# Group-norm setup of a conv, scan, attention and expert block: averaging matrix on GpSimd, convolution taps spread by TensorE, images three and four loaded behind the weights

**Trace summary.** How to read it: one execution, slowest core, us unless ns; L and a number is a source line. 1 busy time by engine, 2 the same in 40 slices (tenths; PEclk the granted TensorE clock), 3 DMA queues, 4 the chain that set the end, 5 groups by cost and what they waited for, 6 DMA issues and landing times.

```text
span 317.8 us, 3664 instructions
## 1 busy us (share of the span) xinstructions
PE 267.6 (84%) x1079; PEld 124.2 (39%) x1079; DVE 231.9 (73%) x502; ACT 186.4 (59%) x322; POOL 16.1 (5%) x18
## 2 busy tenths in 40 slices
PE   4698998897859999788999997989999689992596
PEld 3443433342333224445332454543235255222464
DVE  7554499962447998888989989798999968006461
ACT  1628982984297384886645769747492465651160
POOL 7000120000200000002000000200000000000000
PEclk9999999999779999999999999999999979996579
DMA  6200000000000000000000000000000000000000
GB/s 193 33 0 3 0 0 0 0 1 0 0 1 2 0 0 3 0 0 3 33 1 0 0 0 0 0 0 33 2 0 0 1 0 2 34 0 2 0 0 33
DMA packets 4343, 3.02 MB, mean 10 GB/s; under 512 B 2276, under 2 KB 3432, under 8 KB 4328
## 3 DMA queue, kind: packets, MB, share of 16 engines
q1 hardware_dynamic: 4328, 2.84, 3.0%
HBM read 1.79 MB, written 1.05 MB: 9 GB/s over the span
## 4 chain that ended last, share of the span: by engine, by line
PE 51%; DVE 24%; ACT 17%; issue 6%; DVEq 0%; POOL 0%; ACTq 0%; POOLq 0%
PE pA L541 8%; PE pC L737 7%; PE pC L588 5%; PE pB L668 4%; PE pD L727 4%; PE pD L728 3%; PE pD L772 3%; PE pB L697 3%; PE pC L762 2%; PE pB L541 2%; DVE ln_p L1120 2%; PE pC L596 2%; PE pB L713 2%; ACT db L346 2%; PE pC L800 2%
## 5 line engine op out<-in xcount | busy, mean ns | idle before, releaser
L420 ACT ACTIVATE probs<-pD 128x512 f32<-128x512 f32 x64 | 37.6, 593 | 35.9 <-PE pD L728 35.5
L737 PE MATMUL pC<-probs,v 128*64 128x512 f32 x128 | 34.5, 616 | 1.3 <-issue 0.6
L727 PE MATMUL pD<-keys_hl 128*128 128x512 f16 x64 | 24.6, 384 | 1.6 <-ACT probs L420 1.6
L728 PE MATMUL pD<-keys_lh,keys_hl 128*128 128x512 f16 x64 | 24.3, 379 | 0.0
L588 PE MATMUL pC<-xpad,wconv_pair 128*128 128x512 f32 x48 | 22.0, 608 | 0.2
L772 PE MATMUL pD<-ident,xpad 128*128 128x128 f32 x128 | 19.5, 301 | 2.7 <-issue 2.4
L1197 DVE TENSOR_TENSOR xpad<-xpad,gate 128x512 f32<-128x512 f32 x32 | 20.0, 685 | 0.4 <-PE pD L772 0.2
L772 PEld LDWEIGHTS pD<-ident,xpad 128*128 128x128 f32 x128 | 15.4, 153 | 12.3 <-issue 11.5
L443 ACT ACTIVATE probs<-pD 128x512 f32<-128x512 f32 x32 | 17.7, 593 | 4.1 <-PE pD L772 4.0
L281 POOL TENSOR_TENSOR bcp_t<-hs 16x1024 f32<-16x1024 f32 x4 | 10.0, 2508 | 189.0 <-DVE x L1089 157.2
L727 PEld LDWEIGHTS pD<-keys_hl 128*128 128x128 f16 x64 | 6.2, 97 | 28.7 <-ACT probs L420 18.0
(11 more groups left out here) (216 smaller groups left out, 558.2 us busy)
## 6 DMA issues: line engine op xcount, KB each, us to landing
x_tok<-in_x_dram SPq DMA_DIRECT2D x4, 256.0 KB, 3.7
out_dram<-x SPq DMA_DIRECT2D x3, 256.0 KB, 2.0
out_dram<-x SPq DMA_DIRECT2D x2, 128.0 KB, 1.7
hs<-in_L_conv_conv_w_dram SPq DMA_DIRECT2D x2, 96.0 KB
hs<-in_L_conv_conv_w_dram SPq DMA_DIRECT2D x1, 192.0 KB
w_in<-in_L_conv_w_in_dram SPq DMA_DIRECT2D x2, 64.0 KB
expert<-in_L_ffn_expert_w_dram SPq DMA_DIRECT2D x2, 64.0 KB
bias_blk<-in_L_ffn_expert_b_dram SPq DMA_DIRECT2D x8, 2.0 KB
```

The lines of the kernel that those rows point to most:

```text
L420: act.activation(probs[:, m, half(hh)], pD[:, half(u % 2)], ACT.Exp, scale=KEY_SCALE ** -2, accum_out=o_s[:, m, hh:hh + 1]).then_inc(s["pr ...
L727: pe.matmul(bank, own, keys_hl[:, half(hh)], start=True, stop=False)
L728: pe.matmul(bank, own, keys_lh[:, half(hh)], start=False, stop=True).then_inc(s["sc_made"], 1)
L737: last = pe.matmul(pC[hh * C:hh * C + C, 0:HALF], v1[:, m, 0:C], probs[:, m, half(hh)], start=m == 0, stop=m == J - 1)
```

**Old kernel.**

| what | value |
|---|---|
| median of three runs | 320.57 us (318.96 to 326.11) |
| the profiled execution's own time | 319.54 us |
| its span | 317.8 us |
| busy in the span: PE, DVE, ACT, POOL | 84%, 73%, 59%, 5% |
| the four loads of `x` (256 KB each): issued | 0.95 to 2.76 us, median 3.7 us to landing |
| `w_in` and taps issued | 2.80 to 5.97 us |
| image 0 turned by TensorE | 3.66 to 5.55 us |
| image 2 turned | 11.04 to 12.96 us |
| first sums of the group norm | start at 9.50 and 10.74 us, TensorE waits 0.87 us before the second |
| image 0 normalised: lower half by DVE, upper by ACT | both from 12.69 us, for 0.81 and 1.25 us |
| sums of the second group norm start | 24.93 us |
| granted TensorE clock to 60 us | 1.00 |

**Computes.**

```python
# x: (4, 32, 32, 64) float32, four images of 1024 tokens with 64 channels
def reference(x, ...):
    x = x + conv_scan(_gn(x))          # group norm: 32 groups of 2 channels, per image
    t = to_tokens(x)
    t = t + attention(_ln_t(t))        # softmax(t t^T) t inside each image
    t = t + experts(_ln_t(t))          # 8 experts, the best two of each token
    return from_tokens(t, x)

def conv_scan(x):                      # d_inner 128, d_state 16
    xc, z = split(x @ w_in, 2)
    xc = depthwise_conv3x3(xc, conv_w) + conv_b      # conv_w: (3, 3, 1, 128)
    xa = silu(xc)
    dts, Bp, Cp = split(xa @ w_xproj)
    y = four_direction_selective_scan(xa, softplus(dts @ w_dt + b_dt), -exp(A_log), Bp, Cp, D)
    return (layernorm(y) * ln_w + ln_b) * silu(z) @ w_out
```

**Patch.** GpSimd builds `pair_mean` with a fill and two selects, ahead of its clearing of `xpad`; VectorE built it from the identity with three operations. The taps are loaded once, as one row of 1152 numbers on one partition (three broadcasting loads before), and three matmuls with a row of ones spread them into PSUM, between the two sums of the first group norm; VectorE makes the two `wconv` tiles from there, the first one between the variance and the wait for ScalarE's root. Loads of images 2 and 3 are issued after the weights. Image 3 is turned after `front_pairs(0)`, ScalarE copies it later, and `front_pairs(0)` waits for two weights rather than six.

```diff
--- before.py
+++ after.py
@@ -93,6 +93,8 @@
         gbias = sb("gbias", [C, B])
         probs = sb("probs", [P, J, L])
         xraw = probs[:, 0:B, :]
+        cw_row = probs[0:1, B:B + 2, :].rearrange("p a b -> p (a b)")[:, 0:9 * DI]
+        ones_row = probs[0:1, B + 2, 0:DI]
         xpad = sb("xpad", [P, B, HP, WP])
         xa = sb("xa", [DI, B, L])
         zs = sb("zs", [DI, B, L])
@@ -107,7 +109,6 @@
         db = big("db")
         bu = [big(f"bu{k}") for k in range(4)]
         hs = [big(f"hs{k}") for k in range(4)]
-        cw_pair, cw_last = (hs[1][:, i * 3 * DI:(i + 1) * 3 * DI].rearrange("p (a d) -> p a d", a=3) for i in range(2))
         bcp_t = big("bcp_t")

         b16, c16, bcp = (tile[0:NS, :] for tile in (hs[2], hs[3], bcp_t))
@@ -176,7 +177,8 @@
             sc_made probs_ready att_made oT_ready o_made x3_vec n3_ready t2_made xT2_ready lg_made gate_vec gate_d
             gate_e gate_ready gateT_made gateT_ready xg_ready xgT_made xgT_ready sum_made yT_ready
             moe_made half_done x_done stored
-            x_turned q_turned g_turned live_delta live_w live_bc live_decay live_vec live_clear live_sum norm_vec""".split()
+            x_turned q_turned g_turned live_delta live_w live_bc live_decay live_vec live_clear live_sum norm_vec
+            cw_loaded ones_made cw_spread""".split()
         s = {n: sem(n) for n in names}
         x_loaded = [sem(f"x_loaded{b}") for b in range(B)]
         block = ctx.enter_context(nc.Block())
@@ -189,7 +191,7 @@
         UNIT_ORDER = [(0, 0), (1, 0), (0, 1), (1, 1)] + [(m, hh) for m in range(2, J) for hh in range(2)]
         UNITS = len(UNIT_ORDER)

-        W_LOADS = 16 * 13
+        W_LOADS = 16 * 10
         MOE_LOADS = 16 * (5 + J)
         N_CONSTS = 6

@@ -213,25 +215,35 @@

         def half(hh):
             return slice(hh * HALF, hh * HALF + HALF)
+
+        def group_mean_of(part):
+            first, end = GN_PARTS[part]
+            return pB[0:C, first:end] if part else pA[0:C, first:end]
+
+        def group_var_of(part):
+            first, end = GN_PARTS[part]
+            return pB[0:C, HALF + first:HALF + end] if part else pA[0:C, HALF + first:HALF + end]


         @block.sync
         def _(sp):
             sp.sem_inc(s["stored"], 16)
             sp.sem_inc(s["x_done"], 1)
-            for b in range(B):
+            def load_image(b):
                 sp.dma_start(x_tok[:, b, :, :], x_v[:, b, :, :]).then_inc(x_loaded[b], 16)
+
+            load_image(0)
+            load_image(1)
+            sp.dma_start(cw_row, conv_w.rearrange("a k (o i) d -> (o i) (a k d)", o=1)).then_inc(s["cw_loaded"], 16)
             for part in range(2):
                 sp.dma_start(w_in2[part * C:part * C + C, :], w_in).then_inc(s["w_loaded"], 16)
-            for part in range(2):
-                sp.dma_start(cw_pair[part * C:part * C + C, :, :],
-                             conv_w[:, part, 0, :].partition_broadcast(C)).then_inc(s["w_loaded"], 16)
-            sp.dma_start(cw_last, conv_w[:, 2, 0, :].partition_broadcast(P)).then_inc(s["w_loaded"], 16)
             sp.dma_start(wxp[:], w_xproj).then_inc(s["w_loaded"], 16)
             sp.dma_start(wdt[:], w_dt).then_inc(s["w_loaded"], 16)
             for i, v in enumerate((conv_b, b_dt, D_param, ln_w, ln_b)):
                 sp.dma_start(cols[:, i:i + 1], v.rearrange("(p a) -> p a", a=1)).then_inc(s["w_loaded"], 16)
             sp.dma_start(alog[:], A_log).then_inc(s["w_loaded"], 16)
+            load_image(2)
+            load_image(3)
             sp.dma_start(wout[:], w_out).then_inc(s["moe_loaded"], 16)
             sp.dma_start(router[:], router_w).then_inc(s["moe_loaded"], 16)
             sp.dma_start(router_bias[:], router_b.partition_broadcast(P)).then_inc(s["moe_loaded"], 16)
@@ -264,6 +276,14 @@
             pool.wait_ge(s["ident_made"], 1)
             pool.affine_select(out=ident[:], in_=ident[:], compare_op=ALU.not_equal, fill=1.0, base=0,
                                pattern=[[-1, P]], channel_multiplier=1).then_inc(s["ident_made"], 1)
+            pool.memset(ones_row, 1.0).then_inc(s["ones_made"], 1)
+            pool.memset(pair_mean[:], 0.0).then_inc(s["pair_vec"], 1)
+            for t in range(2):
+                pool.wait_ge(s["pair_vec"], t + 1)
+                pool.affine_select(out=pair_mean[:].rearrange("p (g t) -> p g t", t=2),
+                                   in_=pair_mean[:].rearrange("p (g t) -> p g t", t=2), compare_op=ALU.not_equal,
+                                   fill=0.5, base=-t, pattern=[[-2, C // 2], [0, 2]],
+                                   channel_multiplier=1).then_inc(s["pair_vec"], 1)
             pool.memset(xpad[:], 0.0).then_inc(s["pads_zeroed"], 1)
             pool.memset(w_bc[:], 0.0).then_inc(s["consts_made"], 1)
             pool.memset(mean_d[:], 1.0 / DI).then_inc(s["consts_made"], 1)
@@ -316,12 +336,12 @@
             group_norm(0)
             ahead(0)
             channel_rows(2)
-            channel_rows(3)
-
+
+            act.wait_ge(s["setup_pe"], 1)
+            act.activation(wxT[:], pA[0:DTR, 0:DI], ACT.Copy).then_inc(s["setup_act"], 1)
             act.wait_ge(s["a_clipped"], 1)
             act.activation(a_exp[:], a_clip[:], ACT.Exp).then_inc(s["a_exped"], 1)
-            act.wait_ge(s["setup_pe"], 1)
-            act.activation(wxT[:], pA[0:DTR, 0:DI], ACT.Copy).then_inc(s["setup_act"], 1)
+            channel_rows(3)
             act.wait_ge(s["setup_pe"], 2)
             act.activation(w_delta[:], pA[:, 0:DI], ACT.Copy).then_inc(s["setup_act"], 1)
             def front(b):
@@ -551,28 +571,35 @@

             def group_sums(part):
                 first, end = GN_PARTS[part]
-                sums = (pA, pB)[part]
                 pe.wait_ge(s["pair_vec"], 3)
                 pe.wait_ge(s["gn_vec"], 10 * part + 1)
-                pe.matmul(sums[0:C, first:end], pair_mean[:], gmean[:, first:end],
+                pe.matmul(group_mean_of(part), pair_mean[:], gmean[:, first:end],
                           start=True, stop=True).then_inc(s["gn_sum"], 1)
+                if part == 0:
+                    conv_rows()
                 pe.wait_ge(s["gn_vec"], 10 * part + 5)
-                pe.matmul(sums[0:C, HALF + first:HALF + end], pair_mean[:], gdev2[:, first:end],
+                pe.matmul(group_var_of(part), pair_mean[:], gdev2[:, first:end],
                           start=True, stop=True).then_inc(s["gn_sum"], 1)
+
+            def conv_rows():
+                taps = cw_row.rearrange("p (a k d) -> p a k d", a=3, k=3)
+                pe.wait_ge(s["ones_made"], 1)
+                pe.wait_ge(s["cw_loaded"], 16)
+                for k in range(2):
+                    pe.matmul(pC[k * C:k * C + C, 0:3 * DI], ones_row[:, 0:C], taps[:, :, k, :], start=True, stop=True)
+                pe.matmul(pC[:, HALF:HALF + 3 * DI], ones_row, taps[:, :, 2, :],
+                          start=True, stop=True).then_inc(s["cw_spread"], 1)

             channel_rows(0)
             channel_rows(1)
             pe.wait_ge(s["xraw_made"], 1)
             group_sums(0)
             channel_rows(2)
-            pe.wait_ge(s["xraw_made"], 2)
-            channel_rows(3)

             pe.wait_ge(s["w_loaded"], W_LOADS)
             pe.wait_ge(s["gn_vec"], 6)
             pe.transpose(pA[0:DTR, 0:DI], wxp[:, 0:DTR], ident[:]).then_inc(s["setup_pe"], 1)
-            pe.wait_ge(s["weights"], 6)
-            pe.wait_ge(s["consts_made"], N_CONSTS)
+            pe.wait_ge(s["weights"], 2)

             def image_rows(part, b, hh, dy, dx):
                 r0 = hh * H // 2 + dy
@@ -802,10 +829,15 @@
                 last.then_inc(s["moe_made"], 1)

             front_pairs(0)
+            pe.wait_ge(s["xraw_made"], 2)
+            channel_rows(3)
+            pe.wait_ge(s["weights"], 6)
+            pe.wait_ge(s["consts_made"], N_CONSTS)
             pe.wait_ge(s["setup_act"], 1)
             pe.matmul(pA[:, 0:DI], wxT[:], wdt[:], start=True, stop=True).then_inc(s["setup_pe"], 1)
+            pe.wait_ge(s["xraw_made"], 3)
+            front_rest(0)
             pe.wait_ge(s["xraw_made"], B)
-            front_rest(0)
             group_sums(1)
             pe.wait_ge(s["front_read"], 4)
             delta_rows(0, pD)
@@ -919,16 +951,9 @@
                 return done


-            dve.wait_ge(s["ident_made"], 2)
-            one = ident[0:C, 0:C].rearrange("p (g t) -> p g t", t=2)
-            two = pair_mean[:].rearrange("p (g t) -> p g t", t=2)
-            on("pair_vec", 1)(dve.tensor_copy(two, one[:, :, 1:2].to_broadcast([C, C // 2, 2])))
-            on("pair_vec", 2)(dve.tensor_tensor(two, two, one[:, :, 0:1].to_broadcast([C, C // 2, 2]), ALU.add))
-            on("pair_vec", 3)(dve.tensor_scalar(pair_mean[:], pair_mean[:], 0.5, None, ALU.mult))
-
             def group_norm(part):
                 first, end = GN_PARTS[part]
-                sums, of_part = (pA, pB)[part], slice(first, end)
+                of_part = slice(first, end)
```

(20 more changed lines are left out.)

**Outcome.** The kernel now needs 1.2% more time.

The kernel with the change took 323.24 us, the median of four executions (321.94 to 324.72), against 319.76 us before: the ratio is 1.0119, 95% interval 1.0088 to 1.0150. It is slower, and the time lies outside the predicted range of 318.2 to 321.8 us. Now and then an execution is slower, before and after the change alike; the ratios and intervals leave those out and the medians don't, so a ratio can differ a little from the quotient of two medians.

A forecast was written before the change was run, and what follows sets the result against it. The prediction took the early chain from VectorE's averaging matrix through image 0's group norm to the convolution as the bound. It summed 320.57 - 1.9 + 1.9, with perhaps 0.5 us kept, to 320.0 us, range 318.2 to 321.8.

The forecast's parts named there:

- The statistics start once image 0 is turned, and end near 6.25 us, if VectorE no longer builds the matrix: First group norm, VectorE: without the 4.23 us copy and two small operations, statistics end near 6.25 instead of 8.35 us.
- The spreading costs 2.1 us and delays the variance's sum by 1.2 us: TensorE between the first group norm's sums: three 384-column matmuls, 0.65 to 0.75 us each; variance sum 1.2 us later.
- Image 2 arrives in time: Setup loads: image 2, issued behind the weights, lands by 10.5 us and is turned before image 0's upper half is ready.
- The pairs start near 13.1 us: Convolution's first matmuls: they start when image 0's upper half is ready, near 13.1 instead of 15.00 us, 1.9 us earlier.
- The pairs take 5.95 us there as well: Convolution's first matmuls: TensorE's work only put in another order, six tiles of 512 columns at 5.95 us as before.
- Image 3's turn costs 1.92 us behind the pairs: TensorE between pairs and rest: image 3's turn adds 1.92 us, so the rest starts near 21.1 against 21.37 us.
- What is gained or lost in the setup passes through to the end: First 31 us of the kernel: a microsecond saved there shifts all that follows.
- The other side: Setup: later xpad clearing holds up VectorE's statistics, or image 2 lands after 12 us; 1.5 us back, 321.8 us; no separate chance.

**Why the prediction was wrong.**

**The main cause.** The change made the kernel 1.2% slower (323.24 against 319.76 us, and again 323.98 against 320.60 us) because of TensorE's clock, not of TensorE's work. The convolution's first matmuls, the pairs, start earlier, but they start in a stretch in which TensorE runs at 1.2 GHz. In the four profiles of the changed kernel they start at 12.7 to 13.95 us, the full clock comes at 17.8 to 18.5 us, and they take 7.6 to 8.2 us. In the two profiles of the kernel before they start at 15.00 us, the full clock comes at 15.1 and 16.1 us, and they take 5.5 and 5.95 us. So in the first profile the pairs started 2.2 us earlier than before (12.83 against 15.00 us) and ended at the same time (20.99 against 20.95 us). With image 3 turned ahead of them again, and the rest of the change in place, they took 5.3 us and the kernel 319.31 us (ratio 0.9990); with eight useless turns added on top, so that TensorE had all the work of the changed kernel and one turned image more, it took 319.47 us (ratio 0.9955, 0.9927 to 0.9984).

**What isn't shown about the clock.** With image 3's turn moved away, TensorE has nothing to do for 0.8 to 1.7 us just before the pairs, and it is tempting to say that this pause pulls the clock down. In two profiles the clock fell 0.3 and 0.5 us into the pause, but in one it fell 0.3 us before the pause began, and in the fourth it had not risen at all. It fell in the kernel with image 3 turned ahead too (9.9 us, back at 13.3 us), and in the kernel before with 0.9 us of matmuls added behind the pairs (10.1 us, back at 16.9 us, with two turned images in between and pairs of 6.44 us). What speaks for the pause is one comparison of three profiles that are alike up to 12.7 us: with the pause filled the full clock came at 16.1 us, with image 3's turn in it at 15.9 us, with the pause left empty at 18.4 us. Each is one profile, and the kernel before alone differs by 1.0 us between its two.

**Where the 1.2% lies.** The second group norm's sums start at 25.9 us on average in the changed kernel and at 24.7 us before: 1.2 us come from the setup. The mean of the four spans is 320.7 us against 317.35 us, 3.4 us more, so that 2.2 us lie behind the setup. There all four profiles of the changed kernel have a stretch at half clock between 188 and 198 us (mean granted clock there 0.66 to 0.72), and none of the seven profiles of other kernels has one (1.00). Between the same two instructions of VectorE at either end of it, 10.03 or 10.04 us pass in all four and 7.74 to 7.76 us in all seven, so that the stretch costs 2.3 us and accounts for what is lost behind the setup. That the stretch belongs to the changed kernel is shown by eleven profiles; why it falls there isn't. It isn't a plain delay: the kernel before with 0.9 us of matmuls added in the setup, whose second sums start as late (26.12 us), kept its clock there and was slower by 0.4% only (1.0037, 0.9996 to 1.0077). What stays open is how the setup's clock and the fall at 190 us hang together. And the difference of the spans is not all: 0.2 to 1.0 us more lie outside the span (last section).

Step by step:

- **The statistics start once image 0 is turned, and end near 6.25 us, if VectorE no longer builds the matrix: right.** They ended at 6.47 us, 1.9 us earlier, and GpSimd's clearing of `xpad`, which ran from 2.90 to 6.85 us, did not hold them up: each took 0.69 us. The Trainium skill, SBUF — State Buffer, section "Who interferes with whom", says that copies can lock each other out with GpSimd on a shared port pair, and that VectorE instructions outside the two-port modes with at most one input in SBUF don't. The traces agree: the copy took 4.23 us beside the clearing, the statistics 0.69 us.
- **The spreading costs 2.1 us and delays the variance's sum by 1.2 us: a little too much where the clock was up, too little where it wasn't.** It took 1.72 us on the chain (0.88 and 0.84) in the first profile, where the clock had risen already, and 3.1 us in the second, where it hadn't, with the variance's sum at 9.66 and 10.69 us; before the change it started at 10.74 us. In the slower case the spreading eats the whole gain up to there.
- **Image 2 arrives in time: right.** Its turn started at 10.09 us.
- **The pairs start near 13.1 us: right in three profiles.** They started at 12.83, 12.69 and 12.91 us there, and at 13.95 us in the one with the slow spreading. In the first profile image 0's upper half, for which the prediction had them wait, was ready at 12.69 us, and VectorE's second `wconv` product, for which they also wait, at 12.71 us.
- **The pairs take 5.95 us there as well: this is the step that failed.** The prediction took the duration of the old place over to the new one. It treated TensorE's work as a sum of fixed prices that may be put in any order ("only put in another order"). But the price of these matmuls depended on when they started against the rise of the clock: each microsecond at half clock ahead of it added half a microsecond, from 5.3 us (all at full clock) to 8.16 us (the first 5.6 us of them at half clock). The measured size of the miss is 2.2 us in the first profile, 1.6 to 2.2 us in the four.
- **Image 3's turn costs 1.92 us behind the pairs: too much.** It cost 0.87 us on the chain, since there it ran at full clock. The prediction read 1.92 us from a turn that ran at half clock. It also left out the small matmul for `w_delta` between the pairs and the rest, 0.41 us on the chain: its own terms (13.1 + 5.95 + 1.92 us) give 20.97 us without it and 21.4 us with it, no earlier than the 21.37 us before. The errors partly cancel by luck, and the rest starts at 22.27 us, where 21.1 was forecast.
- **What is gained or lost in the setup passes through to the end: wrong in size.** It holds roughly for the kernel before with 0.9 us of work added (second sums 1.2 us later, 321.13 against 319.80 us). It doesn't for the changed kernel, which lost 2.2 us more behind the setup, nor for the kernel before with the averaging matrix alone moved to GpSimd, whose second sums start 2.4 us earlier and whose median is 1.1 us lower.
- **The other side was named by another way** (the clearing holds up the statistics, or image 2 comes late, and either puts back 1.5 us; that gives 321.5 us from the forecast of 320.0, where 321.8 was written). Neither happened. By the prediction's numbers TensorE would have been without work for 0.3 us ahead of the pairs (10.5 + 1.92 + 0.42 against 13.1 us), and no price was put on that. Image 2 came sooner, at 10.09 us, and its turn took 1.06 us, so that the pause was 1.57 us in the first profile.

The profile before could have warned of it. The granted clock's column shows 1.00 for the whole setup there, but the eight turns of image 2 took 1.92 us, and the same eight took 1.06 us in the changed kernel's first profile: before, they had run at 1.2 GHz. The column holds 1.00 until a change is on record, and the length of equal instructions tells the level.

The Trainium skill, TensorE: Matmul & The Clock Gate, section "Part 1: The HAM clock gate", says that half clock is the state from which the engine starts, that recent activity releases it, and that the point at which it rises varies from run to run. The traces agree: the changed kernel's spreading matmuls ran at the higher level in three profiles (some 1.6 to 1.8 us) and at the lower one in another (3.1 us), and the kernel before reached the higher level at 16.1 us in one profile and at 15.1 us in the other.

**What to carry to other kernels.**

Before a dense run of matmuls is moved to an earlier place, or work in front of it is moved away, look at which clock it will run at there: a run that starts 2.2 us earlier gains nothing if it starts 5.6 us before the clock is up. Where the start falls near a rise of the clock, price the run at both levels, since the rise moves from one execution to the next. The price of an instruction is that of its place; take it from a place with the same neighbours, and check the level by the length of equal instructions where the clock's column has no record yet. And a gain of one or two microseconds at the start is not a gain at the end until several profiles have shown where the clock falls later.

**What was not expected of the hardware.**

- The same instructions can meet a fall of the clock 160 us after the place that was changed: 0.66 to 0.72 in the mean from 188 to 198 us in four of four profiles of the changed kernel, 1.00 in all seven others. Near 80 to 96 us and from 126 to 140 us the falls come and go as well (0.79 before, 1.00 in the changed kernel's first profile; 0.76 in its second).
- The clock can fall while TensorE is busy. In one profile of the changed kernel it fell at 11.0 us, in the middle of a turn, and of the two microseconds before TensorE had been without work for 0.24 us only.
- Filling a pause with useless matmuls did not help: at half clock they took 3.48 us where 1.7 was planned, and the kernel stayed at 1.0098.
- The time outside the span was 1.7 to 1.8 us in every execution of the kernel before whose span is on record, and 1.9 to 2.7 us in the eleven of the changed one (for instance 321.97 against 319.5 us). This adds 0.2 to 1.0 us to the difference. With image 3 turned ahead it was 1.9 to 2.9 us, and with the pause filled 1.7 to 2.0 us; no run explains it.
